# Norm and bias of K and Q fused on DVE, and the weighted x of the state made by ACT

**Profiler page.** How to read it: one execution, slowest core, us unless ns; L and a number is a source line. 1 busy time by engine, 2 the same in 40 slices (tenths; PEclk the granted TensorE clock), 3 DMA queues, 4 the chain that set the end, 5 groups by cost and what they waited for, 6 DMA issues and landing times.

```text
span 514.0 us, 10449 instructions
## 1 busy us (share of the span) xinstructions
PE 380.8 (74%) x2968; PEld 320.0 (62%) x2968; DVE 415.8 (81%) x968; ACT 351.6 (68%) x1051; POOL 245.2 (48%) x306
## 2 busy tenths in 40 slices
PE   1588197386887778826999999996598786787870
PEld 1466054276776667715887888885487676676760
DVE  5867998678989898965888888875568889988995
ACT  4586467747788888876666666664176888877880
POOL 7254254778645455330222222222656676666624
PEclk9999689578999999977999999999557998979986
DMA  8900060123211222063334333332731232222205
GB/s 260 404 28 1 0 206 25 46 67 101 79 61 55 72 73 68 22 190 73 91 96 84 90 84 98 90 73 84 203 72 48 59 76 65 59 72 58 73 11 163
DMA packets 51446, 46.04 MB, mean 90 GB/s; under 512 B 26576, under 2 KB 39648, under 8 KB 51392
## 3 DMA queue, kind: packets, MB, share of 16 engines
q1 hardware_dynamic: 45072, 31.59, 20.9%
q0 software_dynamic: 6032, 13.52, 9.2%
q10 hardware_dynamic: 288, 0.27, 0.2%
HBM read 23.52 MB, written 16.72 MB: 78 GB/s over the span
## 4 chain that ended last, share of the span: by engine, by line
PE 34%; DVE 29%; ACT 16%; issue 12%; POOL 4%; DMA 3%; ACTq 1%; DVEq 0%; SPq 0%; POOLq 0%
PE bank L1233 6%; PE bank L1312 4%; DVE hh L1112 4%; PE bank L1251 4%; ACT xc L627 4%; POOL rows_by_expert L406 3%; DVE hh L1110 3%; PE bank L1280 2%; ACT y L614 2%; PE bank L1225 2%; PE bank L1313 2%; DVE yg L1079 2%; ACT std L620 2%; PE bank L1294 2%; DVE y L1076 2%
## 5 line engine op out<-in xcount | busy, mean ns | idle before, releaser
L415 POOL DMA_INDIRECT hf<-results_by_expert,sidx x64 | 70.1, 1095 | 45.5 <-DVE x_all L1089 24.0
L450 POOL DMA_DIRECT2D results_by_expert<-kq x39 | 28.0, 719 | 108.0 <-DVE kq L1119 104.4
L406 POOL DMA_INDIRECT rows_by_expert<-x_all,sidx x64 | 67.1, 1048 | 20.4 <-issue 16.8
L674 ACT ACTIVATE hf<-bank,bu 128x256 f32<-128x256 f32 x156 | 61.6, 474 | 19.4 <-PE bank L1296 11.7
L1312 PE MATMUL bank<-proj,hh 128*128 x312 | 58.1, 273 | 8.1 <-DVE hh L1112 7.9
L1112 DVE TENSOR_TENSOR hh<-hf,hh 128x512 f16<-128x512 f32 x78 | 54.0, 692 | 2.7
L1233 PE MATMUL bank<-kqt 128*128 128x128 f32 x264 | 44.1, 319 | 16.1 <-ACT kqt L591 14.3
L1313 PE MATMUL bank<-proj,hh 128*128 x312 | 55.7, 219 | 0.0
L1233 PEld LDWEIGHTS bank<-kqt 128*128 128x128 f32 x264 | 38.3, 223 | 22.5 <-ACT kqt L591 20.7
L1294 PE MATMUL bank<-rp,x_all 128*128 128x256 f16 x156 | 43.9, 281 | 11.2 <-DMA rp<-rows_by_expert 11.2
L1014 DVE TENSOR_TENSOR kq<-bcn,rowp 128x512 f32<-128x512 f32 x66 | 42.4, 683 | 10.2 <-ACT bcn L581 5.5
(11 more groups left out here) (270 smaller groups left out, 1124.3 us busy)
## 6 DMA issues: line engine op xcount, KB each, us to landing
el<-ell_rows SPq DMA_DIRECT2D x36, 256.0 KB, 3.2
rows_by_expert<-cs SPq DMA_DIRECT2D x1, 5120.0 KB, 16.9
results_by_expert<-kq POOLq DMA_DIRECT2D x39, 128.0 KB, 2.5
x_all<-x SPq DMA_DIRECT2D x8, 256.0 KB, 6.2
proj<-x SPq DMA_DIRECT2D x8, 256.0 KB, 4.4
out<-cs SPq DMA_DIRECT2D x8, 256.0 KB, 2.3
rp<-rows_by_expert SPq DMA_TRANSPOSE x78, 2.6
hh<-w_up SPq DMA_DIRECT2D x2, 512.0 KB, 8.8
```

The lines of the kernel that those rows point to most:

```text
L406: pool.indirect_dma_start(xg_dram, bass.IndirectOffsetOnAxis(ap=sidx[:, n:n + 1], axis=0), halves[:, t, :, :].rearrange("p q n -> p (q n)" ...
L415: pool.indirect_dma_start(gb[par][:, t, k, :], None, yg_dram, bass.IndirectOffsetOnAxis(ap=sidx[:, 4 * n + 2 * t + k:4 * n + 2 * t + k + 1 ...
L674: g = sc.activation(hf[:, half, c * RB:(c + 1) * RB], up_banks[par][half][:, c * RB:(c + 1) * RB], ACT.Gelu, bias=bu[:, 2 * half + c:][:, ...
```

**Timings so far.**

| | us |
|---|---|
| time, median of 3 | 519.64 |
| time of the profiled execution | 515.87 |
| its span | 514.0 |
| DVE busy | 415.8 (81%) |
| PE busy | 380.8 (74%) |
| ACT busy | 351.6 (68%) |
| POOL busy | 245.2 (48%) |

**Task.**

```python
z, x, Bg, Cg, dd_dt, dd_A, trap, angles = jnp.split(u @ W_in, ...)
K = _rope(_rmsnorm(Bg, B_norm_w)[:, :, None, :] + B_bias, theta)
Q = _rope(_rmsnorm(Cg, C_norm_w)[:, :, None, :] + C_bias, theta)
# by chunk: decayed scores of Q and K times x, plus what the state gives
Wsum = jnp.einsum('bcjh,bcjhp,bcjhn->bchpn', g1c * dec_end, xc, Kc) + ...
Hnext = cd * Hprev + Wsum
y = (y_intra + y_inter + D * x) * silu(z)
out = y @ W_out
```

**Modification.** ACT no longer multiplies K and Q with their norms into `bcn`; DVE multiplies with the norm (a scalar for each partition) and adds the bias in one `scalar_tensor_tensor` that reads `proj`. DVE no longer makes `xw`, the weighted copy of x for the update of the state, by one product over all heads; ACT makes it in four scalings of 64 columns, one for each head, right behind its copy of x out of PSUM and ahead of its copies of the transposed K and Q. It does so for chunks 0 to 2 of a sequence, each in the iteration of the chunk before it.

```diff
--- before.py
+++ after.py
@@ -129,7 +129,6 @@
         ident16 = sb("ident16", [P, P], F16)
         sidx = sb("sidx", [P, 2 * T], I32)
 
-        bcn = sb("bcn", [P, 2 * P])
         kq = sb("kq", [P, 2, 2 * NH * P])
         rp = sb("rp", [P, 4, 2 * NH * NA])
         kqt = sb("kqt", [P, 2, NH * P])
@@ -575,10 +574,13 @@
                     e = sc.activation(em[:, par, h * P:(h + 1) * P], ee[:, par, h * P:(h + 1) * P], ACT.Exp, bias=nell[:, col(h)])
                 e.then_inc(S["e_exp"], 1)
 
-            def norms(at, rb, rc):
-
-                sc.activation(bcn[:, 0:P], proj[:, at(C_B)], ACT.Copy, scale=rb)
-                sc.activation(bcn[:, P:], proj[:, at(C_C)], ACT.Copy, scale=rc).then_inc(S["b_norm"], 1)
+            def weighted(t):
+
+                act.wait_ge(S["x_copied"], t + 2)
+                for h in range(NH):
+                    c = slice(h * HD, (h + 1) * HD)
+                    a = sc.activation(xw[:, t % 2, c], xs_raw[:, t % 2, c], ACT.Copy, scale=ge[:, t * NH + h:t * NH + h + 1])
+                a.then_inc(S["xw_made"], 1)
 
             def zx_out(par, n):
                 act.wait_ge(S["zx_mm"], n + 1)
@@ -593,14 +595,12 @@
 
 
             act.wait_ge(S["small"], N_SMALL)
-            norms(lambda c: slice(c, c + P), r_bc[:, 0, 0:1], r_bc[:, 1, 0:1])
             act.wait_ge(S["e_masked"], 1)
             act.wait_ge(S["route"], R_ALL)
             exps(0, lambda h: slice(h, h + 1))
             zx_out(0, 0)
+            weighted(0)
             kq_out(0)
-            act.wait_ge(S["kq_biased"], 2)
-            norms(lambda c: slice(NP1 + c, NP1 + c + P), r_bc[:, 0, 1:2], r_bc[:, 1, 1:2])
             def recurrence(first, last, moves):
               for i in range(first, last):
                 for j in range(TB):
@@ -630,12 +630,11 @@
 
                     act.wait_ge(S["sz_made"], nxt + 1)
                     act.wait_ge(S["xg_made"], t + 1)
-                    act.wait_ge(S["xw_made"], t + 1)
                     act.wait_ge(S["xc_made"], t + 1)
                     zx_out((j + 1) % 2, nxt)
 
-                    act.wait_ge(S["kq_biased"], 2 * nxt + 2)
-                    norms(lambda c: bass.ds(i * (TB * NP1) + ((j + 2) * NP1 + c), P), r_bc[:, 0, bass.ds(nxt + 1, 1)], r_bc[:, 1, bass.ds(nxt + 1, 1)])
+                    if nxt % TB < 3 and nxt < T:
+                        weighted(nxt)
                     act.wait_ge(S["s_mm"], nxt)
                     kq_out(nxt)
                     act.wait_ge(S["yt_mm"], nxt + 1)
@@ -701,7 +700,7 @@
         def _(dve):
             v = nc.vector
 
-            for name in ("m_made", "y_b", "st_made", "sz_made", "xg_made", "xw_made"):
+            for name in ("m_made", "y_b", "st_made", "sz_made", "xg_made"):
                 dve.sem_inc(S[name], 1)
             dve.wait_ge(S["cols_in"], 16)
             v.tensor_scalar(cross[:, 0:NH], cb_t, wn_b, None, ALU.mult).then_inc(S["cross_made"], 1)
@@ -1007,11 +1006,12 @@
 
             def add_bias(par, n):
 
-                dve.wait_ge(S["b_norm"], n + 1)
                 k4 = kq[:, par, :].rearrange("p (q h n) -> p q h n", q=2, h=NH)
                 b4 = kq_bias.rearrange("p (q h n) -> p q h n", q=2, h=NH)
                 for q in range(2):
-                    s = v.tensor_tensor(k4[:, q], bcn[:, q * P:(q + 1) * P].unsqueeze(1).to_broadcast([P, NH, P]), b4[:, q], ALU.add)
+                    at = n * NP1 + (C_B, C_C)[q]
+                    s = v.scalar_tensor_tensor(out=k4[:, q], in0=proj[:, at:at + P].unsqueeze(1).to_broadcast([P, NH, P]), scalar=r_bc[:, q, n:n + 1],
+                                               in1=b4[:, q], op0=ALU.mult, op1=ALU.add)
                     s.then_inc(S["kq_biased"], 1)
 
             def rotate(ct, par, n):
@@ -1047,7 +1047,6 @@
                     dve.wait_ge(S["x_copied"], nxt + 1)
                     v.scalar_tensor_tensor(out=sz[:, par, :], in0=zt[:, :], scalar=1.0, in1=bank[0][:, 0:DI], op0=ALU.add, op1=ALU.mult).then_inc(S["sz_made"], 1)
                     xr = heads(xs_raw[:, par, :])
-                    v.tensor_tensor(heads(xw[:, par, :]), xr, tok(ge[:, hs], HD), ALU.mult).then_inc(S["xw_made"], 1)
                     v.tensor_tensor(heads(xg[:, par, :]), xr, tok(gg[:, hs], HD), ALU.mult).then_inc(S["xg_made"], 1)
 
                     dve.wait_ge(S["s_mm"], nxt)
@@ -1251,7 +1250,7 @@
                             m = te.matmul(bank[1][:, c], kqt[:, 1, h * P:(h + 1) * P], st[:, (j - 1) % 2, c], start=True, stop=True)
                         m.then_inc(S["inter_mm"], 1)
                     if j < 3:
-                        pe.wait_ge(S["xw_made"], nxt + 1)
+                        pe.wait_ge(S["xw_made"], i * 3 + j + 1)
                         for h in range(NH):
                             c = slice(h * HD, (h + 1) * HD)
                             m = te.matmul(bank[6][:, c], kq[:, par, h * P:(h + 1) * P], xw[:, par, c], start=True, stop=True)
```

**Outcome.** Run time went up by 2.4%.

The changed kernel took 532.72 us (median of four runs, 529.7 to 534.55) against 519.69 us before: ratio 1.0244, 95% interval 1.017 to 1.0318: slower beyond the noise, though the interval leaves open whether by more than 2%. By the ratio that is 12.7 us, two and a half times the 5.0 us that were forecast. The direction was right; the time lies above the range. Ratios here leave out the runs that lie over 1.5% above the fastest of their kernel, so they are not the quotients of the medians, which are over all runs.

What follows compares the result with a forecast made beforehand. The prediction took a ring through all engines as the bound, DVE busiest but idle 0.91 us awaiting ACT in state-using chunks. Losses of 2.8 + 2.2 = 5.0 us gave 524.6 us, range 518.5 to 529.5.

Steps and rivals of the forecast that it cites:

- ACT is the path in chunk 1, and 0.5 us is lost in full: Scaling for chunk 2, made in chunk 1: Q copy ends 418.32, scores start 418.42, so about 0.5 us more is lost.
- The scaling of x for the next sequence's chunk 0 costs 0.25 to 0.4 us: K copy had waited 0.24 us for the transposes, so 0.25 to 0.4 us is lost, less where DVE is later.
- The scaling for chunk 1 fits behind PE: ACT's scaling of x for a sequence's chunk 1 was claimed to fit behind PE's work.
- DVE's saving is worth little: DVE loses a 256-column product per chunk, 0.42 us, but mm waits 0.25 us for the scores, so little is gained.
- The fused norm and bias of DVE keeps the old price: DVE's fused bias in each chunk keeps its 512 columns, so it was given the plain sum's old price.
- The sum, 0.8 us in a sequence of the first half and 0.55 us in one of the second, 5.0 us: 0.8 us in some 3.5 first-half sequences plus 0.55 us in each of 4 second-half ones: 2.8 + 2.2 = 5.0 us slower.

**Why the direction held and the size did not.**

The main cause of the 12.7 us: the four scalings of x that ACT makes in chunk 1 of each sequence stand ahead of its K and Q copies. ACT had nothing to spare there: before the change PE's next scores started 0.09 us behind the end of the Q copy. PE now waits 0.5 us more for these scores, and in the three sequences of the first recurrence that began at full clock its granted clock fell right behind that wait from full to half speed, 2.4 to 1.2 GHz, for the next chunk or part of it (0.54 and 0.81 as means). With this one group moved behind the exponentials, and all else of the change kept, the kernel took 522.72 us against 532.72 us. With nothing of the change but 0.29 us of ACT work in the same place, the old kernel took 526.6 us against 519.9 us.

How much of it is the clock can be estimated from the timed runs, each of which has its mean granted clock on record. In 44 runs of the kernel before, the clock went from 0.881 to 0.919 and the time from 526.02 down to 510.54 us (correlation -0.84), about 3.3 us for each 0.01. The changed kernel had 0.8825 on average against 0.8986. By that slope some 5 us go with the lower clock and 7 to 8 us do not. For the kernel with only the 0.29 us of ACT work added (0.8865) it is some 4 us, and 3 us that do not, where the waits alone are 2.3 us. These are estimates: the slope is that of the old kernel's own scatter, and it does not say which of the two moves the other.

Point by point:

- *ACT is the path in chunk 1, and 0.5 us is lost in full.* Right: the interval between the scores of two chunks grew from 7.45 to 7.95 us in each of three sequences of the first recurrence.
- *The scaling of x for the next sequence's chunk 0 costs 0.25 to 0.4 us.* Near, a little under: 0.20 us, 6.87 to 7.07 us.
- *The scaling for chunk 1 fits behind PE.* Right: the interval was 6.67 us before and 6.66 us after.
- *DVE's saving is worth little.* Nothing of it is seen in the first recurrence. In the second, the intervals to the next chunk 0 were 7.59, 7.58 and 7.13 us, where they had been 8.59, 8.72 and 8.27 us. But that compares a granted clock of 1.00 with one of 0.80 to 0.84, so it does not show DVE's part. Where both kernels had eight filler products for PE in chunks 1 and 2, and a clock of 1.00, a second-recurrence interval to chunk 3 was 7.62 us after the change and 8.03 us before it, and one to the next chunk 0 was 7.57 us and 7.81 us. So something is regained there, against 0.50 us more to chunk 2 (8.53 and 8.03 us). The kernel as a whole did not gain from the freed DVE: with all three scalings behind the exponentials it took 0.9978 of the time before (0.9935 to 1.0022).
- *The fused norm and bias of DVE keeps the old price.* Wrong by 0.06 us for one operation: 744 ns against 683 ns. It decided nothing: with the fused operation alone, and x still weighted by DVE, the kernel took 0.9982 of the time before (0.9943 to 1.002). The Trainium skill, in "VectorE: DVE Perf Modes", section on the TRN2 errata, prices a float32 tensor_tensor of N elements at (N+151)/0.96 ns, an estimate of 691 ns for 512; the trace has 683 ns for the plain sum of before.
- *The sum, 0.8 us in a sequence of the first half and 0.55 us in one of the second, 5.0 us.* This is the step that failed. The 0.8 us was right (0.76 us measured at full clock), but it was counted as if all chunks kept the clock that they had before. In the profiled executions the last three sequences of the first recurrence cost 10.1 us more: 2.3 us of waits, and 7.8 us in four intervals at a lower clock. In the longest of the four PE was busy 10.58 us with what took 6.14 us. The last three of the second recurrence cost 5.1 us more, and there the clock was 0.90 against 0.93. The term of the clock, which the sum lacked, was the larger one in the first recurrence; in the second the two were not told apart.

The clock acts as an amplifier also in the kernel with only the 0.29 us of ACT work added: 2.3 us of waits, and a loss of 6.7 us by the medians or 8.1 us by the ratio. The Trainium skill, in "TensorE: Matmul & The Clock Gate", Part 1, says that a hardware block gates PE's clock by how busy the engine has been recently, between 1.2 and 2.4 GHz. By that rule a longer wait of PE can lower the clock; the traces agree in that the clock fell behind the lengthened waits (0.81 and 0.54 of full in the chunks after them, 1.00 in the whole of the first recurrence from 135 us on before the change). They do not make it a rule that forecasts: in the second recurrence of the changed kernel three of six falls came behind a wait of 0.93 us that had been 0.92 us before the change, and with filler products in two chunks of four, PE was busy 15.18 of 15.2 us in those two, and the clock still fell in the chunks behind them (0.87). What exactly tips it is open. The shares of waits and clock in the two recurrences are those of one profiled execution of each kernel; that the wait costs more than itself rests on the timed runs as well.

With filler products in both, the medians of the changed kernel and the old one differ by 6.0 us (525.86 and 519.91 us), where they differed by 13 us without. That fits the waits without most of the clock's part: 5.4 us, eight of 0.5 us and seven of 0.2 us. The ratios of the two to the kernel before, 1.0147 and 1.0089, would make it 3 us, and each interval is about 1% wide, so the size stays rough.

**What to carry to other kernels.**

Look where work lands in the receiving engine's order, not only at its busy share: ACT was busy only 68% of the span, but had nothing to spare ahead of the two copies for which PE waits. Where PE runs at full clock with short gaps, a new wait can cost two to three and a half times its length; find out with a tiny delay put in that place alone: here 0.29 us in each of eight sequences cost 7 to 8 us. And relieving the engine that is busiest over the span (DVE, 81%) brings little where that engine itself waits for another.

**What the runs showed of the hardware.**

- 0.29 us of ACT work in eight places cost 8.1 us by the ratio (1.0156, 1.0089 to 1.0224; 6.7 us by the medians). The waits account for 2.3 us of it. Behind one of them the same PE products took longer: 7.74 us in place of some 6.1 us in a chunk, at a granted clock of 0.81.
- Two ACT scalings of 64 columns by a fixed number delayed the next ACT operation by 0.29 us in that kernel, 0.15 us for each. Four with a scale for each partition, read from a tile, delayed it by 0.97 us in the changed kernel, 0.24 us for each.
- DVE's multiply and add in one operation, with a scalar for each partition, took 744 ns at 512 columns, 61 ns more than the plain sum of the same width.
- A DVE operation was seen stretched beside work of POOL. In the kernel with the one scaling moved behind the exponentials, DVE's product for the gated y, 0.42 us elsewhere, took 2.23 us while POOL ran an operation of 2.17 us, and the last interval of the first recurrence was 9.08 us in place of 6.88 us. Before the change, and after it, the same product took 1.14 us there and ended 0.2 us after that POOL operation began. The kernels with all scalings late, with the fused bias alone and with fillers show the 2.2 us too and have 8.9 to 9.1 us there, so about 2 us of their times are of this place and not of what they were built to test. The timeline of the kernel with one scaling moved:

```profile
223.76 2.17 POOL L445 TENSOR_TENSOR proj<-bds,proj 1x1024 f16<-1x1024 f32 x1
223.99 2.23 DVE L1080 TENSOR_TENSOR yg<-y,sz 128x256 f32<-128x256 f32 x1
```
